# Layer norm of the second feed-forward spread over the units of the chunk before, with its statistics two chunks ahead

### What is the reference?

```python
x = x + 0.5 * L0_ffn(layernorm(x))
x = x + L0_attn(layernorm(x))
x = x + 0.5 * L0_ffn(layernorm(x))
x = x + 0.5 * L1_ffn(layernorm(x))
x = x + L1_attn(layernorm(x))
x = x + 0.5 * L1_ffn(layernorm(x))

def layernorm(x):          # over the 256 columns of a row
    return (x - mean(x)) / sqrt(var(x) + 1e-5)

def L1_ffn(x):             # W1 1024x256, W2 256x1024, both rounded to -1, 0, 1
    h = gelu(x @ ternary(W1).T + b1)
    return h @ ternary(W2).T + b2
```

### Which lines change?

In both passes `norm` of a chunk is cut into its four rows. Rows 0, 1 and 2 of chunk i + 2 follow units 5, 6 and 7 of chunk i, and row 3 follows unit 0 of chunk i + 1; its transposes stay after unit 4 of chunk i + 1. The statistics of chunk i + 2 are taken behind units 0, 1 and 2 of chunk i in three steps, and GpSimd's `spread` for chunk i + 2 follows the bias of chunk i. So that chunk 1 of a pass is ready when the pass starts, the stage before it (`ffn0` or `attn1`) does statistics, spread and norm of chunk 1 as well. As `ffn0` is also followed by the first attention (S = 1), that one no longer does those for its chunk 1.

```diff
@@ -222,18 +222,20 @@
             pool.wait_ge(s_nb, 2 * F + 1)
             pool.tensor_scalar(nb[b][:, :], nb[b][:, :], -1.0, None, ALU.mult).then_inc(s_nb, 1)
 
-        def norm(act, S, i):
+        def norm(act, S, i, rows=range(4)):
             F = 16 * S + i
             b = F % 2
-            act.wait_ge(s_nb, 2 * F + 2)
-            if S in (0, 2) and i:
-                act.wait_ge(s_qxv, 8 * S + i)
-            elif F:
-                act.wait_ge(s_xt, 2 * F)
-            for j in range(4):
+            if 0 in rows:
+                act.wait_ge(s_nb, 2 * F + 2)
+                if S in (0, 2) and i:
+                    act.wait_ge(s_qxv, 8 * S + i)
+                elif F:
+                    act.wait_ge(s_xt, 2 * F)
+            for j in rows:
                 t = act.activation(XN[:, j, :], X[:, 4 * i + j, :], ACT.Identity,
                                    scale=rs[b][:, j:j + 1], bias=nb[b][:, j:j + 1])
-            t.then_inc(s_xn, 1)
+            if 3 in rows:
+                t.then_inc(s_xn, 1)
 
         def add_bias(pool, S, i, bias, count):
             pool.wait_ge(s_xn, 16 * S + i + 1)
@@ -657,6 +659,7 @@
                     norm(act, S + 1, 0)
                 if n in (8, 9) and S == 0:
                     attn0_set_act(act, n - 8)
+            norm(act, S + 1, 1)
 
         def ffn0_dve(dve, S):
             tb = 32 * S
@@ -689,6 +692,9 @@
                         stats(dve, *chunk(16 * S + i + 2), k)
                 if n < NT and j == 3 and i + 2 < NS:
                     x_scale(dve, S, i + 2)
+                if n == NT:
+                    for k in range(8):
+                        stats(dve, S + 1, 1, k)
                 if n < NT:
                     dve.wait_ge(s_sg, t + 1)
                     dve.wait_ge(s_gu, 3 * t + 3)
@@ -732,6 +738,7 @@
                     spread(pool, *chunk(16 * S + i + 2))
                 if n < NT and j == 3 and i + 2 < NS:
                     x_value(pool, S, i + 2)
+            spread(pool, S + 1, 1)
 
         def ffn0_banks(pe, S):
 
@@ -1061,7 +1068,6 @@
 
             proj(0, (0, 1))
             proj(0, (2, 3))
-            norm(act, 1, 1)
             act.wait_ge(s_dn, NT)
             for n in range(NT + 1):
                 m = n - 1
@@ -1133,8 +1139,6 @@
                             in1=a0tmp[j % 2][:, k, :], op0=ALU.mult, op1=ALU.add)
                     t.then_inc(s_ss, 1)
 
-            for k in range(8):
-                stats(dve, 1, 1, k)
             late(0)
             for n in range(NT + 2):
                 i, j = n // 4, n % 4
@@ -1161,7 +1165,6 @@
         def attn0_pool(pool):
             attn0_ready(pool)
             add_bias(pool, 1, 0, bot[:, :], 0)
-            spread(pool, 1, 1)
             add_bias(pool, 1, 1, bot[:, :], 0)
             for n in range(NT):
                 i, j = n // 4, n % 4
@@ -1415,10 +1418,12 @@
                 if m > 7:
                     act.wait_ge(s_d1, tb + m - 7)
                 act.activation(Hh[w][:, :], Hf[u][:, :], ACT.Copy).then_inc(s_hh, 1)
-                if f == 2 and (i + 1 < NS or S == 3):
-                    norm(act, *chunk(16 * S + i + 1))
+                if f == 0 and (0 < i < NS - 1 or i == NS - 1 and S == 3):
+                    norm(act, *chunk(16 * S + i + 1), (3,))
                 if f == 4 and (i + 1 < NS or S == 3):
                     turn_x(i + 1)
+                if f > 4 and (i + 2 < NS or i + 2 == NS and S == 3):
+                    norm(act, *chunk(16 * S + i + 2), (f - 5,))
                 if S == 3 and f == 6 and 3 < i < 8:
                     attn1_set_act(act, i - 4)
 
@@ -1437,9 +1442,9 @@
                     dve.wait_ge(s_hh, tb + m + 1)
                     dve.tensor_tensor(Hl[m % 8][:, :], Hf[m % 4][:, :], Hh[m % 8][:, :].bitcast(F32),
                                       ALU.subtract).then_inc(s_hl, 1)
-                    if f == 0 and (i + 1 < NS or S == 3):
-                        for k in range(8):
-                            stats(dve, *chunk(16 * S + i + 1), k)
+                    if f < 3 and (i + 2 < NS or i + 2 == NS and S == 3):
+                        for k in ((0, 1), (2, 3), (4, 5, 6, 7))[f]:
+                            stats(dve, *chunk(16 * S + i + 2), k)
                     if f == 6 and (i + 1 < NS or S == 3):
                         low(i + 1)
                     if S == 3 and f == 3 and 1 < i < 10:
@@ -1461,12 +1466,9 @@
 
         def ffn1_pool(pool, S):
             for i in range(NS):
-                if i:
-                    spread(pool, S, i)
                 add_bias(pool, S, i, B2[:, :], 0)
-            if S == 3:
-                spread(pool, 4, 0)
-                spread(pool, 4, 1)
+                if i + 2 < NS or S == 3:
+                    spread(pool, *chunk(16 * S + i + 2))
 
         def store_sp(sp):
             for i in range(NS):
@@ -1795,7 +1797,7 @@
                     bt = n // 8 - 1
                     act.wait_ge(n_wz, 7 * bt + 3)
                     act.activation(RM[bt % 2][:, :], RM[bt % 2][:, :], ACT.Exp).then_inc(n_wx, 1)
-                if n < NT and j == 1 and i < NS:
+                if n < NT and j == 1:
                     norm(act, *chunk(64 + i + 1))
 
         def attn1_dve(dve):
@@ -1903,7 +1905,7 @@
                     if y % 4 == 0:
                         dve.wait_ge(s_xn, 64 + y // 4 + 1)
                     dve.tensor_tensor(X[:, y, :], pair1("o", y)[:, 0:256], X[:, y, :], ALU.add).then_inc(s_xd, 1)
-                if n < NT and j and i + 1 < NS:
+                if n < NT and j and i < NS:
                     for k in ((0, 1), (2, 3), (4, 5, 6, 7))[j - 1]:
                         stats(dve, *chunk(64 + i + 2), k)
                 if n % 8 == 1 and 8 < n < NT + 2:
@@ -1921,7 +1923,7 @@
         def attn1_pool(pool):
             for n in range(NT + FAR + 1):
                 p, r, i, j = n - 2, n - FAR, n // 4 + 1, n % 4
-                if n < NT and j == 0 and i < NS:
+                if n < NT and j == 0:
                     spread(pool, *chunk(64 + i + 1))
                 if 0 <= p < NT:
                     pool.wait_ge(n_rc, 2 * p + 2)
```

### What did one profiled run look like?

One profiled execution on the slowest core, in us unless ns is written; L12 is line 12 of the kernel. 1 busy time (PEld: TensorE's weight loads), 2 busy tenths in 40 slices (PEclk: granted clock), 3 DMA queues, 4 the chain that ended last, 5 costly groups with the idle time before them and its releaser, 6 DMA issues.

```text
span 2790.3 us, 75964 instructions
## 1 busy us (share of the span) xinstructions
PE 2565.9 (92%) x31464; PEld 2148.2 (77%) x31464; DVE 1795.8 (64%) x4190; ACT 1369.6 (49%) x2281; POOL 1146.1 (41%) x1382
## 2 busy tenths in 40 slices
PE   4999999989989969999999899988999999969998
PEld 3888788777777757877887688877888888848887
DVE  7887788445655558888876466554656656545554
ACT  4444444244444424434443577765444544427776
POOL 5555555333333325555554333311443443453332
PEclk9999999899999989999999999999999999989999
DMA  5000000000110010000000000000000000000001
GB/s 174 1 6 1 1 1 1 1 18 22 22 22 22 22 46 1 1 1 1 1 1 1 17 1 1 1 9 19 17 17 18 17 17 18 19 1 23 31 31 38
DMA packets 67557, 45.85 MB, mean 16 GB/s; under 512 B 13184, under 2 KB 66192, under 8 KB 67216
## 3 DMA queue, kind: packets, MB, share of 16 engines
q1 hardware_dynamic: 67216, 41.00, 5.4%
HBM read 15.78 MB, written 8.40 MB: 9 GB/s over the span
## 4 chain that ended last, share of the span: by engine, by line
PE 25%; issue 13%; POOL 11%; DVE 8%; ACT 6%; SPq 0%; DMA 0%; POOLq 0%; DVEq 0%; ACTq 0%
PE ps L591 5%; PE ps L46 3%; PE ps L48 3%; PE ps L47 3%; PE ps L246 2%; PE ps L1373 2%; ACT XN L234 2%; DVE st L203 2%; POOL rs L219 2%; PE ps L1374 2%; POOL a1pry L1943 2%; POOL a1pry L1945 2%; POOL a1l L1931 2%; ACT gHf L1413 2%; DVE XTL L256 1%
## 5 line engine op out<-in xcount | busy, mean ns | idle before, releaser
L591 PE MATMUL ps<-WDT,fHT 128*128 128x256 f32 (+1 forms) x1536 | 386.0, 394 | 8.7 <-ACT fHT L642 8.7
L591 PEld LDWEIGHTS ps<-WDT,fHT 128*128 128x128 f32 (+1 forms) x1536 | 283.4, 192 | 82.4 <-issue 42.8
L1438 DVE TENSOR_TENSOR gHl<-gHf,gHh 128x512 fp32r<-128x512 f32 x256 | 180.6, 707 | 256.3 <-ACT gHh L1417 256.1
L720 POOL TENSOR_TENSOR fV<-fH,frc 128x704 f32<-128x704 f32 x128 | 178.3, 1393 | 339.3 <-DVE frc L709 339.3
L46 PE MATMUL ps<-WGH,XTH 128*128 128x512 f32 (+1 forms) x768 | 312.6, 407 | 2.4 <-DVE XTL L256 1.4
L48 PE MATMUL ps<-WGL,XTH 128*128 128x512 f32 (+1 forms) x768 | 289.0, 376 | 0.0
L47 PE MATMUL ps<-WGH,XTL 128*128 128x512 f32 (+1 forms) x768 | 288.5, 376 | 0.0
L1388 PE MATMUL ps<-W2T,gHh 128*128 128x256 f32 x1024 | 257.8, 285 | 0.0
L1390 PE MATMUL ps<-W2T,gHl 128*128 128x256 f32 x1024 | 255.1, 281 | 0.0
L234 ACT ACTIVATE XN<-X,nb,rs 128x256 f32<-128x256 f32 x384 | 198.8, 589 | 69.0 <-POOL nb L223 69.0
L1373 PE MATMUL ps<-XTH,W1T 128*128 128x512 f32 x512 | 208.9, 408 | 18.9 <-DVE XTL L256 16.4
(11 more groups left out here) (225 smaller groups left out, 6386.6 us busy)
## 6 DMA issues: line engine op xcount, KB each, us to landing
X<-in_x SPq DMA_DIRECT2D x16, 512.0 KB, 8.9
a0vp<-a0vt SPq DMA_DIRECT2D x256, 32.0 KB, 1.9
a1vp<-a1vk SPq DMA_DIRECT2D x256, 32.0 KB, 2.2
out<-X SPq DMA_DIRECT2D x16, 512.0 KB, 2.9
tws<-in_w SPq DMA_DIRECT2D x2, 1024.0 KB, 7.6
WN<-in_wgu SPq DMA_DIRECT2D x3, 384.0 KB, 6.1
a0km<-in_wqkv SPq DMA_DIRECT2D x2, 384.0 KB, 3.2
a1pry<-in_aw SPq DMA_DIRECT2D x1, 768.0 KB, 4.9
```

Source lines behind the costliest of these rows:

```text
L591: h = pe.matmul(down, HT[n % 2][0:m, c, :], WDT[0:m, c, :], start=(c == 0), stop=(c == 5))
L1438: dve.tensor_tensor(Hl[m % 8][:, :], Hf[m % 4][:, :], Hh[m % 8][:, :].bitcast(F32), ALU.subtract).then_inc(s_hl, 1)
```

### How long did it take before?

| | |
|---|---|
| median of 3 runs | 2789.87 us (2786.36 to 2793.04) |
| profiled execution, its own time | 2792.29 us |
| its span in the profile | 2790.3 us, granted TensorE clock 0.977 |
| TensorE matmul busy | 2565.9 us (92%) |
| TensorE weight loads busy | 2148.2 us (77%) |
| VectorE busy | 1795.8 us (64%) |
| ScalarE busy | 1369.6 us (49%) |
| GpSimd busy | 1146.1 us (41%) |
| `norm` (L234), all stages | 384 rows, 589 ns mean, 198.8 us |
| first pass of the second feed-forward (S = 3) | from 1551 us to about 1850 us |
| second pass (S = 5) | from about 2495 us to the end |

### What did the forecast say?

TensorE was taken to bound both passes of the second feed-forward, its idle time being what can be won. Terms: 34.8 + 2 + 3 - 3 = 37 us, 2789.9 - 37 = 2753 us, range 2743 to 2767.

### Faster or slower?

Faster: a run takes 1.7% less time than it did.

| | before | after |
|---|---|---|
| median, same chips | 2791.45 us (2786.36 to 2801.63, 4 runs) | 2745.54 us (2740.65 to 2748.86, 4 runs) |
| ratio | | 0.9833 (95% interval 0.9813 to 0.9854) |
| span of the profiled execution, granted clock | 2790.3 us, 0.977 | 2746.9 us, 0.975 |
| first product to last product of the pass S = 3 | 1551.0 to 1844.6: 293.6 us | 1547.1 to 1817.6: 270.5 us |
| the same, S = 5 | 2494.5 to 2785.5: 291.1 us | 2471.7 to 2742.1: 270.4 us |

The account below looks back on a forecast made before the run.

Parts of the forecast that it names:

- The main cause: Second feed-forward, both passes: TensorE waits before the transposes until ScalarE has normalised the next chunk; an earlier chain removes 34.8 us.
- waits for `XN`: Before the transposes in both passes: 31 waits, 18.0 and 16.8 us, all on the path, 34.8 us that should go.
- more than the shown wait, 29 steady chunks: Drained pipeline in front of each transpose: about 0.1 us each, 3 us in 30 chunks, to be won.
- the same and the slow restart, two first chunks: First chunk of each pass: two slow restarts of TensorE behind the long waits, worth perhaps 2 us more.
- longer waits for `XTL`: At each chunk's first unit: the wait, 16.3 us in sum, stays and may grow; 3 us given back.
- What a wait costs beyond its idle time: In front of each transpose in both passes: the drained pipeline costs about 0.1 us, 3 us in 30 chunks.
- The price on ScalarE: A norm row behind the sixth unit can make the seventh's gelu and low parts 0.1 us late: 3 us given back.
- The step that missed: The moves out of the attention stage and into the drain of the first feed-forward were counted as nothing.
- The way to slower that the prediction named: ScalarE stands for nb behind the sixth unit, gelus behind it: 1.4 us in 30 chunks, 42 us, 2795 us; slower 0.03.

### Why was the prediction right, and where its terms were off?

**The main cause.** The kernel became 46 us faster because TensorE no longer stands before the transposes for rows that ScalarE has not normalised yet: 34.8 us of waits before, none after. The prediction said that TensorE, which bounds both passes of the second feed-forward, stands once per chunk before the transposes until ScalarE has normalised the next chunk, and that starting that chain earlier takes these waits away. That is shown. The 34.8 us of waits for `XN` (31 of them) are gone, a steady chunk went from 17.84 to 16.73 us, and all of that lies in the one unit with the transposes, 3.87 to 2.76 us. Moving nothing but the statistics, one unit earlier, made every steady chunk 16.73 us as well, and the kernel 27.6 us faster (2762.4 against 2790.0 us). It was lateness and nothing else: the statistics came one unit too late, so that ScalarE, when it reached `norm`, stood 1.15 us for `nb`, and TensorE 0.90 us for ScalarE. The Trainium skill, "Perfetto Trace Analysis", section "Optimization Strategy", says to find what a gap waits on and then to make that dependency start sooner or complete faster; the trace agrees: a start of the statistics 2.7 us sooner (0.55 in place of 3.23 us into the chunk) was enough.

**What wasn't the cause.** The spreading of the rows and of the statistics. With both in one block again, and only the lead kept, steady chunks took the same 16.73 us, and the kernel 2740.8 us against 2745.5 and, measured again, 2739.6 us with them spread. A late gelu costs nothing as long as its product is wanted units later: the block of 2.07 us stood before a gelu in every chunk, and TensorE waited for none in a steady one.

**The sum.** The prediction had 37 us; the passes gave 43.7 us.

| term | predicted | measured | how |
|---|---|---|---|
| waits for `XN` | 34.8 | 34.8 | none left |
| more than the shown wait, 29 steady chunks | 3 | 6.4 | 29 x 1.123 = 32.6, less the 26.2 of waits in them |
| the same and the slow restart, two first chunks | 2 | 4.7 | units 4 to 6 shorter by 7.3 and 6.0, less the 8.6 of waits |
| longer waits for `XTL` | -3 | -2.2 | 1.22 and 0.94, in the two first chunks alone |
| sum of the passes | 37 | 43.7 | |
| the first attention | 0 | 3.4 | its first wait, 3.86 to 0.45 us |

*What a wait costs beyond its idle time* was put at 0.1 us and is 0.22 us. The traces show where it is. In the changed kernel the transposes start 0.23 us after the start of a product that lasts 0.39 us; with the wait they started 1.30 us after it, 1.07 us later, of which the profile counts 0.90 as idle, because it counts from the modelled end of the product. The other 0.17 us is the time by which the two overlap where nothing waits. The transposes themselves took 1.09 in place of 1.03 us. The Trainium skill, "TensorE: Matmul & The Clock Gate", section "Step-by-step: what each phase is for", has the drain of one matmul overlap the fill of the next; the trace agrees, with an overlap of 0.16 us between the product and the transposes.

*The slow restart* was undersized. In chunk 0 of the first pass the granted clock was 0.84 before and 1.00 after: behind the wait of 4.45 us TensorE ran at a granted clock of 0.50, 1.2 in place of 2.4 GHz, in the next 4.6 us. The transposes took 1.97 us against 1.04 us, and the next unit 3.56 us against 1.96 us.

*The price on ScalarE* was placed wrongly. The prediction feared that a row of norm behind the sixth unit makes the next gelu, and with it the low parts, 0.1 us late in every chunk. A steady chunk paid nothing; the wait for `XTL` is 0.52 to 0.55 us in both kernels, but for two of 0.64 and 0.68 us before. Only in chunk 0, where ScalarE starts behind TensorE and never catches up, did it cost something: that wait grew from 0.54 to 1.77 us in the first pass. With norm in a block behind the last unit it was 0.83 us. Of the 0.94 us between these two, 0.49 us is the row of norm behind the sixth unit, five times the 0.1 us of the prediction. The other 0.44 us is VectorE's subtraction ahead of `XTL`, which took 1.17 in place of 0.73 us. GpSimd's bias ran beside it in both kernels, and took 3.28 us where the subtraction was long and 3.73 us where it was short. In the second pass the wait was 1.48 against 0.97 us, and there the row accounts for nearly all of it.

*The step that missed* was to count as nothing that chunk 1 of the first attention is now prepared in the feed-forward before it. For that feed-forward it holds: TensorE idled 44 to 45 us there in all seven traces. For the attention it doesn't. GpSimd's program in the attention had the bias of chunk 1, which waits for `XN`, ahead of the first `a0kp`, and TensorE waited 3.86 us for that. With chunk 1 prepared in the stage before it waited 0.45 us. With this preparation alone in the kernel before, the wait was 0.42 us and the first output 3.5 us sooner, and with it taken back from the changed kernel the wait was 4.0 us again. The whole stage took 448 to 452 us in four traces with it and 455 to 458 us in three without, and TensorE idled 38 to 39 us in it against 43 to 45 us. What makes up the few us beyond the first wait stays open. The time of the kernel before with this preparation alone, 0.9987 (0.9972 to 1.0003) of the kernel before, doesn't resolve it.

The way to slower that the prediction named, ScalarE reaching the row behind the sixth unit before `nb`, did not come. In a chunk of the second pass `nb` was ready at 2513.97 us and the row behind the sixth unit began at 2517.33 us, 3.4 us later, where the prediction gave it some 3 us to spare. ScalarE shows no wait for `nb` in the steady chunks of the first pass, where it had 13.8 us of them.

### What carries over to other kernels?

When the bounding engine shows the same short wait in every iteration, follow it back to the first link of the chain that starts late, and move that one: here one unit of lead on the statistics was worth as much per chunk as the whole rearrangement. Splitting the block of norm into pieces paid nothing here, as nothing behind the block was wanted soon; test lead and splitting apart. Look also at the first iteration of a stage, which pays its own price (11 us of 46 here), and at every in-order program that waits for the moved work, not only at the engine that does it.

### What did the runs show of the hardware?

The same GpSimd addition on 128x4 (`ve`) took 0.57 or 0.58 us in every chunk of the two passes before, where it ran beside VectorE's 128x512 subtraction (start 2520.76 against 2520.59 us, 0.66 us long), and 0.23 us in 28 of 30 after, where VectorE was idle. With the statistics back in one block behind unit 0 and the lead kept it took 0.57 or 0.58 us again. Timelines of GpSimd, before and after:

```profile
2520.76 0.57 POOL L217 TENSOR_SCALAR ve<-mv 128x4 f32<-128x4 f32 x1 [10.26 <-DVE mv L209]
```

```profile
2512.02 0.23 POOL L217 TENSOR_SCALAR ve<-mv 128x4 f32<-128x4 f32 x1 [11.53 <-DVE mv L209]
```

It goes the other way too: beside GpSimd's bias, from 2513.93 us on, one subtraction of VectorE took 1.23 us in place of 0.69 us. Where the subtraction beside the bias stayed short, the bias was long: 3.72 us before (from 2525.30 us on, the subtraction 0.78 us) against 3.29 us after. Of 256 such subtractions 4 took over 0.9 us before and 27 after. None of this reached TensorE in a steady chunk; in chunk 0 of the first pass a subtraction of 1.17 in place of 0.73 us is 0.44 us of the wait of 1.77 us.
